# High probabilities times both latent halves in one product of 130 columns

### Which function is being tuned?

```python
kv_latent = jnp.einsum('bsd,ld->bsl', x, w_kv_down)
v = jnp.einsum('bsl,ql->bsq', kv_latent, w_v_up).reshape(B, S, H, D).transpose(0, 2, 1, 3)
...
scores = jnp.einsum('bhsd,bhtd->bhst', q, k) / jnp.sqrt(jnp.float32(D))
scores = scores + causal[None, None]
probs = jax.nn.softmax(scores.astype(jnp.float32), axis=-1).astype(q.dtype)
out = jnp.einsum('bhst,bhtd->bhsd', probs, v)
```

### What does the change do?

For the first three query tiles of a chunk, high probabilities times all 130 columns of `LS` is one product; the query tiles lie 130 columns apart in the bank, and the low sums stay in columns of their own. The fourth tile keeps its three products, since four times 130 columns do not fit in a bank of 512. At a chunk's end ScalarE copies the low sums of three tiles out, ahead of its exponentials of that slot, and VectorE adds them before it divides.

```diff
+WIDE = 3
...
+        def sums(c, at, tiles, n):
+
+            return bass.AP(OO, c % 2 * CH + at, [[2 * CH, P], [LCOLS, tiles], [1, n]])
...
+        OLOW = sb("OLOW", [P, WIDE, L])
...
-                        o = OO[:, c % 2, t * P:t * P + L + 1]
+                        o = OO[:, c % 2, t * LCOLS:t * LCOLS + L + 1]
                         ts = slice(t * P, (t + 1) * P)
-                        pe.matmul(o, PH[:, b, j, ts], LS[:, k0 + j, 0:L + 1],
-                                  start=(k0 + j + t == 0), stop=False, skip_group_check=True)
-                        pe.matmul(o[:, 0:L], PH[:, b, j, ts], LS[:, k0 + j, LOW:LOW + L],
-                                  start=False, stop=False, skip_group_check=True)
+                        if t < WIDE:
+                            pe.matmul(OO[:, c % 2, t * LCOLS:(t + 1) * LCOLS], PH[:, b, j, ts], LS[:, k0 + j, 0:LCOLS],
+                                      start=(k0 + j + t == 0), stop=(k0 + j == 4 * c + t), skip_group_check=True)
+                        else:
+                            pe.matmul(o, PH[:, b, j, ts], LS[:, k0 + j, 0:L + 1],
+                                      start=False, stop=False, skip_group_check=True)
+                            pe.matmul(o[:, 0:L], PH[:, b, j, ts], LS[:, k0 + j, LOW:LOW + L],
+                                      start=False, stop=False, skip_group_check=True)
                         mm = pe.matmul(o, PL[:, b, j, ts], LS[:, k0 + j, 0:L + 1],
                                        start=False, stop=(k0 + j == 4 * c + t), skip_group_check=True)
...
                 v.wait_ge(unit_summed, units + PBUF)
-                o = OO[:, c % 2, :].rearrange("p (t n) -> p t n", n=P)
-                v.reciprocal(RL[:, c % 2, :], o[:, :, L]).then_inc(rl_ready, 1)
+                v.wait_ge(parts_copied, chunks + 1)
+                v.tensor_tensor(sums(c, 0, WIDE, L), sums(c, 0, WIDE, L), OLOW[:, :, :], ALU.add).then_inc(parts_added, 1)
+                v.reciprocal(RL[:, c % 2, :].unsqueeze(2), sums(c, L, 4, 1)).then_inc(rl_ready, 1)
                 v.wait_ge(rl_ready, chunks + 1)
-                v.tensor_tensor(ON[:, 4 * c:4 * c + 4, e % 2, :], o[:, :, 0:L],
+                v.wait_ge(parts_added, chunks + 1)
+                v.tensor_tensor(ON[:, 4 * c:4 * c + 4, e % 2, :], sums(c, 0, 4, L),
                                 RL[:, c % 2, :].unsqueeze(2).to_broadcast([P, 4, L]), ALU.mult).then_inc(normed, 1)
...
+            def low_sums(c, chunks, units):
+
+                act.wait_ge(unit_summed, units + PBUF)
+                act.wait_ge(parts_added, chunks)
+                act.activation(OLOW[:, :, :], sums(c, LOW, WIDE, L), ACT.Copy).then_inc(parts_copied, 1)
+
             def slot(w):
+                e, u = divmod(w - 1, UNITS)
+                if 0 < w <= TOTAL and u in CHUNK_END:
+                    low_sums(CHUNK_END[u], chunk(e, CHUNK_END[u]), w)
```

More of the change, by code:

```diff
@@ L305, in build @@
         rl_ready, acc_ready = sem("rl_ready"), sem("acc_ready")
+        parts_copied, parts_added = sem("parts_copied"), sem("parts_added")
         x1_stats, x1_std, x1n, x1t, x1t_copied = (sem("x1_stats"), sem("x1_std"), sem("x1n"), sem("x1t"),
```

### What does the profiler show before the change?

The page is one execution under the profiler, slowest core; times in us unless marked ns, Lnnn a source line. Parts: engine busy times, 40 slices in busy tenths (PEclk is TensorE's granted clock), DMA queues, the critical chain, the costliest instruction groups (busy, mean ns, idle before and its releaser), DMA issues.

```text
span 802.4 us, 24533 instructions
## 1 busy us (share of the span) xinstructions
PE 760.3 (95%) x9962; PEld 503.7 (63%) x9962; DVE 663.1 (83%) x1620; ACT 493.7 (62%) x857; POOL 618.6 (77%) x521
## 2 busy tenths in 40 slices
PE   4678999999999999999999999999999999999877
PEld 2334666766676667666776667666766667676534
DVE  7959898888988899888878897989888987774684
ACT  6755666566666667566656665666656566666654
POOL 1176989789987989798878988798979988988200
PEclk9959999999999999999999999999999999999999
DMA  8351011301031011301120102201130113000224
GB/s 247 88 123 36 2 41 42 81 2 42 9 72 44 6 37 42 80 2 42 42 63 19 41 2 57 66 3 41 42 81 3 41 41 81 2 3 2 55 52 105
DMA packets 25808, 37.70 MB, mean 47 GB/s; under 512 B 5472, under 2 KB 11232, under 8 KB 25696
## 3 DMA queue, kind: packets, MB, share of 16 engines
q1 hardware_dynamic: 25696, 36.13, 18.8%
HBM read 6.69 MB, written 1.05 MB: 10 GB/s over the span
## 4 chain that ended last, share of the span: by engine, by line
PE 70%; DVE 20%; issue 5%; ACT 4%; POOL 1%; DMA 0%; ACTq 0%; DVEq 0%; POOLq 0%
PE ST L614 12%; PE ST L615 12%; PE WK L592 11%; PE OO L634 7%; PE OO L636 7%; PE OO L632 7%; DVE MP L1102 5%; DVE WK L1098 2%; DVE WK L1151 2%; DVE XN L1154 2%; DVE XN L1159 1%; PE ST L618 1%; PE WK L644 1%; PE WK L580 1%; PE WK L582 1%
## 5 line engine op out<-in xcount | busy, mean ns | idle before, releaser
L1404 ACT ACTIVATE PR<-ST,SX 128x512 f32<-128x512 f32 (+3 forms) x640 | 378.3, 620 | 207.3 <-PE ST L615 129.2
L1593 POOL TENSOR_TENSOR PL<-PR 128x1024 f16<-128x1024 f32 x192 | 362.4, 1896 | 66.7 <-ACT PR L1404 66.0
L1102 DVE TENSOR_REDUCE MP<-WK 128x1 f32<-128x512 f32 x384 | 259.9, 685 | 63.1 <-PE WK L592 61.4
L632 PE MATMUL OO<-LS,PR 128*128 128x65 f16 x2176 | 230.6, 192 | 0.4 <-POOL PL L1598 0.2
L634 PE MATMUL OO<-LS,PR 128*128 128x64 f16 x2176 | 230.2, 193 | 0.0
L636 PE MATMUL OO<-LS,PL 128*128 128x65 f16 x2176 | 229.7, 192 | 0.0
L614 PE MATMUL ST<-QS,KK 128*128 128x512 f16 (+3 forms) x640 | 222.4, 348 | 2.2 <-ACT PR L1404 0.3
L592 PE MATMUL WK<-KK,QS 128*128 128x512 f16 (+3 forms) x640 | 222.6, 351 | 1.8 <-DVE MP L1102 1.1
L615 PE MATMUL ST<-QM,KL 65*128 65x512 f16 (+3 forms) x640 | 223.5, 349 | 0.0
L632 PEld LDWEIGHTS OO<-LS,PR 128*128 128x128 bf16 x2176 | 201.7, 97 | 27.7 <-POOL PL L1598 0.6
L634 PEld LDWEIGHTS OO<-LS,PR 128*128 128x128 bf16 x2176 | 200.1, 97 | 23.1
(11 more groups left out here) (257 smaller groups left out, 886.8 us busy)
## 6 DMA issues: line engine op xcount, KB each, us to landing
KK<-SG SPq DMA_DIRECT2D x62, 128.0 KB, 2.4
QS<-SG SPq DMA_DIRECT2D x60, 128.0 KB, 2.3
QM<-SG SPq DMA_DIRECT2D x30, 128.0 KB, 2.4
KL<-SG SPq DMA_DIRECT2D x30, 128.0 KB, 2.3
SG<-COS SPq DMA_DIRECT2D x16, 128.0 KB, 2.3
X<-x SPq DMA_DIRECT2D x4, 256.0 KB, 4.2
COS<-cosT SPq DMA_DIRECT2D x2, 512.0 KB, 7.0
SIN<-sinT SPq DMA_DIRECT2D x2, 512.0 KB, 10.7
```

The source lines that it names most:

```text
L632: pe.matmul(o, PH[:, b, j, ts], LS[:, k0 + j, 0:L + 1], start=(k0 + j + t == 0), stop=False, skip_group_check=True)
L1102: v.tensor_reduce(best, WK[:, bank_of(n), 0:w], AX.X, ALU.max).then_inc(piece_done, 1)
L1404: act.activation(PR[:, g % PBUF, j, n0:CH], ST[:, scores_bank(g, j), n0:CH], ACT.Exp, scale=SX[:, min(g // (2 * UNITS), 1):min(g // (2 * U ...
L1593: pool.tensor_tensor(PL[:, b, :, :], PR[:, b, :, :], PH[:, b, :, :], ALU.subtract).then_inc(low_probs, 2)
```

### What were the times without the change?

| | |
|---|---|
| time, median of 3 runs | 804.17 us (803.83 to 806.47) |
| profiled execution | 804.16 us, span 802.4 us |
| TensorE matmul busy | 760.3 us (95%) |
| VectorE busy | 663.1 us (83%) |
| GpSimd busy | 618.6 us (77%) |
| ScalarE busy | 493.7 us (62%) |
| chain that ended last | TensorE 70%, VectorE 20%, issue 5%, ScalarE 4% |

### What was expected?

The prediction took TensorE to bound the kernel from 80 to 720 us, with VectorE next fullest. From 804.2 us it took 5.2 us saved by merged products and added 6.5 us of chunk-end waits: 805.5 us, within 799 to 814 us.

### Faster or slower?

Slower: a run takes 3.4% more time than it did.

The changed kernel takes 832.70 us (831.31 to 833.81) against 805.11 us before: a ratio of 1.0342, interval 1.0319 to 1.0364. The forecast was 805.5 us within 799 to 814 us.

A forecast was written before the change was run, and what follows sets the result against it.

The forecast's parts named there:

- The saving of the products: On TensorE, one matmul and its weight load fewer in 1,536 places: 3.4 ns each, 5.2 us in all, all on the path.
- VectorE's delay per chunk end: At 64 chunk ends VectorE waits for ScalarE's copy (0.4 us), then adds (0.35 us), ending about 1.1 us later.
- the 70 us set equal to it: VectorE's delay over 64 chunks, up to 70 us, said to be as much as its idle time (12 us in 80).
- How much of it TensorE feels: TensorE's four work banks, two slots of slack, absorb most of VectorE's delay; 0.1 us per chunk end remains, 6.5 us.
- Losses near the rotary works: Where VectorE is full, its delay comes out as TensorE's waits for a bank, put at 0.1 us per chunk end, 6.5 us.
- That the copy is often hidden since VectorE runs behind: At chunk ends VectorE often runs behind, hiding ScalarE's copy; then only the addition's 0.35 us each, 22 us, is added.

### Why was the prediction wrong?

The forecast was 805.5 us (799 to 814) and the kernel took 832.70 us, 27.6 us more than before. The main cause: at a chunk's end VectorE, which works its queue in order, stands idle until ScalarE has copied the low sums out, then adds them, and reaches the row maxima and rotary works behind that so late that TensorE waits for it. It is shown by what was taken away: without copy and addition the kernel with the same wide products took 802.76 us; and with all work kept, moving the addition and division behind the slot's row maxima in 16 of the 64 places took it from 832.70 us to 818.14 us. (A slot is the stretch that holds one unit's sums, two row-maximum pieces and the works beside them; the main stage is all slots from the first unit's sums to the last's.) For even heads the path is shown by that reordering. For odd heads it is read from the traces; there the same move made the loss larger.

**The saving of the products: right in kind, put too high.** A place where two products became one was to save 3.4 ns, since a fixed part of an instruction goes and the columns stay, 5.2 us in all. The wide products alone shortened the main stage by 4.2 us, 2.7 ns a place, and the kernel by 2.75 us (805.51 to 802.76 us). The Trainium skill's page "TensorE: Matmul & The Clock Gate", section "Wait — 56ns, not 53.3ns?", puts the distance from one matmul's start to the next, at the full clock, at the columns' time plus about 2.5 ns; by that, an estimate is 2.5 ns less 0.4 ns for the one added column, 3.2 us over 1,536 places. The trace agrees in kind, with 4.2 us in the main stage.

**VectorE's delay per chunk end: right in size.** About 1.1 us was put down, from a copy of 0.4 us behind an exponential and an addition of 0.35 us. The copy took 0.33 us, the addition 0.36 us, and VectorE waited 36.0 us over 64 ends, 0.56 us on average, so 0.93 us of delay in the mean. The mean hides the places: behind chunks 1 and 2 of even heads the wait was 0.92 and 0.99 us, and those ends cost most; behind chunk 3 of odd heads it was 0.57 us, and TensorE lost nothing. Two of the prediction's figures do not come out of its own terms: the end of the exponential, the copy, the addition and the division's 0.63 us (488.38 + 0.4 + 0.35 + 0.63 = 489.76 us) make a delay of 1.2 us, and VectorE's idle time from 80 to 720 us was 90 us, more than the 70 us set equal to it. Neither moved the forecast.

**How much of it TensorE feels: wrong, and this step failed.** The text took four work banks as two slots of slack and put 0.1 us per end on the path, 6.5 us (64 ends make 6.4). The main stage lost 31.5 us to it (27.3 us of lengthening plus the 4.2 us saved), 0.5 us per end. The work banks were not what bounded it: waits for one come to 4.4 us in the list of TensorE's waits, waits for row maxima to 16.5 us. TensorE transposes a chunk's row maxima one slot after the chunk's last piece, and the division of chunks 1 and 2 stands right ahead of that last piece in VectorE's queue. Before, the maxima were ready 0.34 us ahead of the transpose in the case looked at, about 0.2 us more than it needed; a delay of 1.3 us there (0.95 us wait, 0.37 us addition) left TensorE waiting 0.85 us. Such waits had been 1.1 us in all, and the slots that hold them lost 14.7 us in even heads and 5.4 us in odd heads. The profile before named this wait: from 80 to 740 us it was the largest entry of TensorE's list, 1.1 us, small because the slack was just enough.

**Losses near the rotary works: right in kind, not in size.** They were expected as waits for a work bank. In odd heads three crowded slots lost 11.2 us, partly that way (3.7 us of waits for a work bank), and partly by a longer way: VectorE finishes a rotary sum late, ScalarE waits for it (1.38 us in the case shown, 0.38 us before) with exponentials queued behind, and TensorE waits for its score bank, 4.3 us in these slots. With the additions alone the first kind was there already (2.4 us) and the second hardly (0.35 us). ScalarE's own copies are not to blame: kept alone, reading a constant table, they left the kernel at 803.08 us.

**That the copy is often hidden since VectorE runs behind: wrong in the main.** In 49 of 64 ends the addition waited for the copy. With additions but no copies the kernel took 810.05 us, so 22.7 of the 30 us between the kernel with the wide products alone (802.76 us) and the changed one come with the copy and the wait for it.

The Trainium skill's page "Perfetto Trace Analysis", section "Tensor Engine Instruction (MATMUL, LD_WEIGHTS)", says that ScalarE, VectorE and GpSimd keep strictly to their order, and that TensorE's freedom is limited: it can pull weight loads ahead of matmuls. The trace agrees for VectorE: a maximum piece that TensorE had started at 447.76 us was reduced at 449.72 us, behind an addition that itself was waiting.

### What carries over to other kernels?

A buffer's depth tells how late an engine may free it, not how late it may be with a result: for each instruction put ahead of others in an in-order queue, look behind it for the first result that another engine needs soonest, and take the slack from that pair of rows. A hand-off between two busy engines costs the wait in the second one's queue as well as the two operations. Where it must be, it belongs behind the work that others wait for, if nobody needs its own result as soon: moved behind in even heads it gave back 14.6 us, in odd heads, where TensorE transposes the divided chunk one slot later, the slots behind went from 5.4 us lost to 12.7 us.

### What did the hardware show?

The operations themselves held little that was unexpected. ScalarE's copy of 128x192 took 327 ns on average when it read the sums' bank and 356 ns when it read a table in SBUF. A product's record does not tell what the product costs: it lasts 220 ns at 130 columns and 192 ns at 65, while the starts in a row of products lie about 57 ns and 30 ns apart. By the records, one product of 130 columns in place of two would save 165 ns (192 + 193 - 220); the main stage shows 2.7 ns.
